# A pipelined attention and expert kernel: row scores seven ticks ahead of key scores instead of eight

## The edit

The row scores of a tick now belong to the key scores seven ticks later. The splits (mx), the turnings (off) and two of the stack loads get other ticks and slots: each split comes one tick later than before, and each turning two slots after its split, where it came four slots after it.

```diff
+LEAD = 7
...
 ATTN_ITEMS = [
-    (0, 0, "stk3"), (0, 3, "off1"), (1, 0, "vp3"), (3, 3, "mx2"), (4, 3, "off2"), (7, 3, "mx3"), (8, 3, "off3"),
+    (0, 0, "stk3"), (1, 0, "vp3"), (0, 3, "mx1"), (1, 1, "off1"), (4, 3, "mx2"), (5, 1, "off2"), (8, 3, "mx3"),
+    (9, 1, "off3"),
 ]
 LATE_ITEMS = [
-    (4, 0, "v-"), (4, 0, "v"), (4, 1, "stk0"), (8, 1, "stk1"), (8, 2, "vp0"), (10, 1, "vp1"), (11, 3, "mx0"),
-    (12, 1, "stk2"), (12, 3, "off0"), (13, 0, "vp2"), (15, 3, "mx1"),
+    (4, 0, "v-"), (4, 0, "v"), (5, 1, "stk0"), (9, 1, "stk1"), (8, 2, "vp0"), (10, 1, "vp1"), (12, 1, "stk2"),
+    (13, 0, "vp2"), (12, 3, "mx0"), (13, 1, "off0"),
 ]
...
     def score(self, tick):
 
-        knd, v = (self.steps, self.u) if tick < 8 else (self.late, self.u + 1)
-        return knd, v, 2 + tick // T if tick < 8 else (tick - 8) // T
+        i = tick + LEAD
+        knd, v = (self.steps, self.u) if i < TICKS else (self.late, self.u + 1)
+        return knd, v, i % TICKS // T, i % T
...
-                n = (b.u + 1) * NJ * TICKS + NJ * (tick - 8) + c
+                n = NJ * (b.u * TICKS + tick + LEAD) + c
...
-                    unit = u + 1 if g < 2 else u
+                    unit = u + 1 if g < 1 else u
                     split_max(unit, g, (unit * NQ + g + 1) * NJ * T)
```

More of the change, by code:

```diff
@@ L168, in slot_step @@
                     if op[0] == "S":
-                        self.users.append(("S", (b.u + 1) * NJ * TICKS + NJ * (tick - 8) + int(op[1])))
+                        self.users.append(("S", NJ * (b.u * TICKS + tick + LEAD) + int(op[1])))
         def item(b, name):
@@ L846, in score_tile @@
             def score_tile(b, tick, c):
-                knd, v, g = b.score(tick)
+                knd, v, g, t = b.score(tick)
                 if not knd:
                     return
-                t = tick % T
-                n = (b.u + 1) * NJ * TICKS + NJ * (tick - 8) + c
+                n = NJ * (b.u * TICKS + tick + LEAD) + c
                 if t == 0 and c == 0:
@@ L1083, in slot_step @@
             def slot_step(b, tick, c):
-                knd, unit, g = b.score(tick)
+                knd, unit, g, t = b.score(tick)
                 if not knd:
                     return
-                t = tick % T
                 keys = (t + 1) * P if knd == "A" else S
-                n = (b.u + 1) * NJ * TICKS + NJ * (tick - 8) + c
+                n = NJ * (b.u * TICKS + tick + LEAD) + c
                 dve.wait_ge(s_full, n + 1)
```

## What the kernel has to compute

```python
h = _layernorm(x) * (1 + ca) + sa
x = x + ga * attn(h)                      # causal, 16 heads
h = _layernorm(x) * (1 + cb) + sb
x = x + gb * ffn(h)

def ffn(x):
    gate_logits = x.mean(axis=1) @ gate_w.T + gate_b
    _, top_idx = top_k(gate_logits, 2)
    gate_weights = softmax(gate_logits)
    expert_outs = [encoder_layer(x, weights[e]) for e in range(4)]   # unmasked attention, MLP
    return einsum("be,ebsd->bsd", gate_weights * mask(top_idx), expert_outs)
```

## Where the time went without the edit

| | before |
|---|---|
| median of 3 runs | 794.21 us |
| the profiled execution | 797.59 us, span 795.5 us |
| TensorE (PE) busy | 709.3 us, 89% |
| VectorE (DVE) busy | 576.7 us, 72% |
| ScalarE (ACT) busy | 491.5 us, 62% |
| GpSimd (POOL) busy | 258.0 us, 32% |
| row maxima, L1091 | 768 reductions, mean 616 ns |
| row scores, L859 | 768 matmuls, mean 366 ns |
| turning of maxima, L916 | 192 transposes, mean 228 ns |

### Profiler output for the unedited kernel

One profiled execution on the slowest core, in us unless ns is written; L12 is line 12 of the kernel. 1 busy time (PEld: TensorE's weight loads), 2 busy tenths in 40 slices (PEclk: granted clock), 3 DMA queues, 4 the chain that ended last, 5 costly groups with the idle time before them and its releaser, 6 DMA issues.

```text
span 795.5 us, 13359 instructions
## 1 busy us (share of the span) xinstructions
PE 709.3 (89%) x4680; PEld 334.2 (42%) x4680; DVE 576.7 (72%) x1352; ACT 491.5 (62%) x994; POOL 258.0 (32%) x470
## 2 busy tenths in 40 slices
PE   5489998998989989989989999999998999999943
PEld 3245554554543332344335344344433533533422
DVE  3377677776879889887986986887887798697111
ACT  3136666666565766776776676667677667667711
POOL 4212234233150160052352332415415233134263
PEclk9669999998999999999999999999999999999977
DMA  3752432716316425523414414324152332140000
GB/s 87 193 155 62 151 98 61 238 39 213 85 46 185 108 68 153 151 64 117 122 42 150 122 46 147 95 71 148 33 164 63 117 84 59 31 124 2 31 20 13
DMA packets 80042, 78.77 MB, mean 99 GB/s; under 512 B 4260, under 2 KB 76644, under 8 KB 79976
## 3 DMA queue, kind: packets, MB, share of 16 engines
q1 hardware_dynamic: 79976, 77.93, 34.0%
HBM read 44.81 MB, written 32.52 MB: 97 GB/s over the span
## 4 chain that ended last, share of the span: by engine, by line
PE 71%; DVE 19%; POOL 3%; DMA 2%; ACT 2%; issue 2%; SPq 1%; POOLq 0%; DVEq 0%; ACTq 0%
PE pv_ps L905 18%; PE shared L859 17%; PE st_ps L879 16%; DVE row_max L1091 8%; PE shared L947 6%; PE shared L959 4%; PE shared L952 3%; PE shared L916 2%; DVE stats L1038 2%; PE shared L941 2%; PE shared L862 1%; DVE max_parts L1102 1%; PE st_ps L882 1%; DVE max_parts L1104 1%; DMA k_scratch<-k_parts 1%
## 5 line engine op out<-in xcount | busy, mean ns | idle before, releaser
L1091 DVE TENSOR_REDUCE row_max<-shared 128x1 f32<-128x512 f32 (+3 forms) x768 | 435.3, 616 | 111.9 <-PE shared L859 57.5
L736 ACT ACTIVATE probs<-st_ps 128x512 f32<-128x512 f32 (+3 forms) x768 | 376.2, 542 | 164.5 <-PE st_ps L879 103.3
L859 PE MATMUL shared<-kstk,qstk 72*128 72x512 bf16 (+3 forms) x768 | 255.9, 366 | 17.8 <-DVE row_max L1091 13.4
L879 PE MATMUL st_ps<-qstk,kstk 75*128 75x512 bf16 (+3 forms) x768 | 259.3, 361 | 8.3 <-ACT probs L736 8.3
L905 PE MATMUL pv_ps<-probs,vpad 128*32 128x512 f32 (+3 forms) x1536 | 187.4, 560 | 0.7 <-ACT probs L736 0.7
L859 PEld LDWEIGHTS shared<-kstk,qstk 72*128 72x128 bf16 x768 | 76.9, 100 | 189.9 <-DVE row_max L1091 95.0
L879 PEld LDWEIGHTS st_ps<-qstk,kstk 75*128 75x128 bf16 x768 | 75.0, 100 | 70.3 <-ACT probs L736 13.4
L638 POOL COPY vpad<-v_sb 128x128 f32<-128x128 f32 x48 | 13.8, 290 | 160.5 <-PE pv_ps L905 160.5
L905 PEld LDWEIGHTS pv_ps<-probs,vpad 128*32 128x32 f32 x1536 | 30.4, 108 | 66.1 <-ACT probs L736 32.7
L862 PE MATMUL shared<-mask_q,id_b 128*128 128x128 bf16 x256 | 57.4, 234 | 0.0
L655 POOL TENSOR_TENSOR q_r<-q_f,q_parts 128x512 f32<-128x512 f32 x11 | 12.8, 1159 | 134.6 <-ACT q_parts L779 134.6
(11 more groups left out here) (142 smaller groups left out, 686.4 us busy)
## 6 DMA issues: line engine op xcount, KB each, us to landing
qstk<-q_scratch SPq DMA_DIRECT2D x48, 288.0 KB
kstk<-k_scratch SPq DMA_DIRECT2D x48, 288.0 KB
q_scratch<-q_parts SPq DMA_DIRECT2D x33, 384.0 KB, 3.9
k_scratch<-k_parts SPq DMA_DIRECT2D x33, 384.0 KB, 4.4
w_post<-in_w_exp SPq DMA_DIRECT2D x8, 579.5 KB, 4.9
rows_post<-in_rows_exp SPq DMA_DIRECT2D x8, 384.0 KB, 4.7
w_in<-in_w_exp SPq DMA_DIRECT2D x8, 193.0 KB, 2.6
q_scratch<-q_parts SPq DMA_DIRECT2D x6, 192.0 KB, 4.3
```

Source lines behind the costliest of these rows:

```text
L736: nc.scalar.activation(probs[:, tick % PBUF, slot, lo:S], st_ps[:, (NJ * tick + slot) % RING, lo:S], ACT.Exp, scale=SCALE).then_inc(exp_do ...
L859: ins = nc.tensor.matmul(dst[:, 0:keys], qstk[0:KROWS, h, t * P:(t + 1) * P], kstk[0:KROWS, h, 0:keys], start=True, stop=(knd == "B"))
L879: ins = nc.tensor.matmul(st_ps[:, i % RING, lo:S], kstk[0:KALL, h, key * P:(key + 1) * P], qstk[0:KALL, h, lo:S], start=True, stop=(b.step ...
L1091: v.tensor_reduce(row_max[:, g % 2, t, c:c + 1], shared[:, use.bank(("S", n)), 0:keys], AX.X, ALU.max)\
```

## Measured

The edit saved 0.9% of the run time.

The changed kernel takes 789.49 us (median of 20 runs, 785.56 to 794.62), the kernel before 796.94 us in the runs beside it: a ratio of 0.991, 95% interval 0.9892 to 0.9928. The direction was right; the gain is half of the 14 us forecast. The profiled execution took 789.27 us, span 787.5 us.

A forecast was written before the change was run, and what follows sets the result against it. TensorE, busy 89% of the span, was taken to bound the kernel. Gains of 11 us (second-stage), 3 us (first-stage) and 2 us (fill), less 2 us of new waits, left 14 us off 794.2: 780 us, range 772 to 791.

The forecast's parts named there:

- loss side: At the closer turns of the row maxima: about 2 us lost to new small TensorE waits.
- GpSimd stretches the split: Fourth head group's split, second-stage units: three of four small VectorE operations take 1.01 to 1.14 us beside GpSimd work.
- The waits counted as gains: TensorE's waits before turning the maxima: 8 second-stage units at 1.4 us give 11 us, half of 5 first-stage places 3 us.
- The closer turn as a loss: Turn two slots after its split, not four: a split of about 1.9 us mostly hides, new waits about 2 us.
- The rival of the prediction: Closer turns catch TensorE waiting at most of 48 splits, 0.5 us each, 24 us against 16: 802 us; slower given 0.09.
- The shorter fill: At the kernel's start: one tick of row scores less, four reductions of 0.62 us, some 2 us gained.

## Looking back

### Why the prediction was wrong by half

The forecast was 14 us faster, the measurement about 7 (789.5 against 796.9 us, ratio 0.991). The main cause of the gain is that one split of row maxima, that of head group 3, no longer meets a string of GpSimd work in the second-stage units; moving that split and its turn (the transposition on TensorE) alone, in the kernel before, took the time to 771.5 us, 24 us faster. What failed is the loss side of the sum: it set 2 us against the gains, for small waits at the closer turns, and nothing for TensorE's clock. The main cause of the missing half is another line of the same change: the split of group 0 was put directly ahead of the gate (the chain of small VectorE operations that picks the experts) in the causal units and the unit behind them, TensorE's waits beside the gate grew, and its clock fell behind them. With the split and turn of group 0 alone moved, the kernel before took 808.3 us, 12.7 us slower.

- **GpSimd stretches the split: right.** In the second-stage units the split of group 3 fell from 3.5 to 1.7 us, and over the kernel TensorE's idle time behind reductions before the turns, 18.4 us, became 4.6 us. Three added GpSimd products beside another split stretched that one from 0.80 to 2.11 us. The Trainium skill, "SBUF — State Buffer", section "Who interferes with whom", says that casts and tensor_scalar in their two-port modes, and VectorE operations with two SBUF inputs, can be held up by GpSimd through a shared port, and that tensor_reduce never is. The traces agree: the split's cast, its tensor_scalar and its tensor_tensor took 1.01 to 1.14 us instead of 0.17, and the maxima's reductions, which read PSUM, kept their 0.69 us beside GpSimd work.
- **The waits counted as gains, 11 us in second-stage and 3 us in first-stage units: right.** Of TensorE's waits before the turns, the eight counted in the second stage, 11.2 us, are gone, and the five counted in the first stage fell from 7.2 to 4.3 us. Two of those remain at 1.27 us each, in two causal units where the split of group 3 still meets GpSimd's work (3.08 us, where it took 2.75).
- **The loss side, 2 us for new waits and nothing for the clock: this step failed.** TensorE's waits for exponentials rose from 8.3 to 17.3 us. Of these 9 us, 3.2 came at ticks 13 and 14 of the four units with a gate: VectorE does the split there, one reduction, then the gate's chain (3.0 us), and ScalarE, which makes the exponentials, stands 2.29 us for the gate's logits where it stood 1.56 (last causal unit). The prediction looked at the waits that the change takes away, not at what stands beside the splits at their new ticks. The causal units and the unit behind them went from 267.7 to 277.8 us, 10.1 us longer, although TensorE's time outside its busy time stayed at 22 us: what grew was its busy time, from 245.6 to 255.7 us, and with it the time at the lower of its two clock levels, 1.2 GHz (half clock), from 20.8 to 41.9 us.
- **The clock also gave something that was not in the sum.** The six full second-stage units went from 383.6 to 367.7 us, 15.9 us. An undisturbed one gained 1.8 us, and four of them had 13.7 us at half clock in the kernel before, which cost 5.9 us (64.97, 64.96, 64.96 and 64.91 us against 63.46). Six extra score products placed inside the 1.58 us wait before a turn there, with the split left where it was, took that half-clock time away and made the kernel before 4 us faster. At the same price, an estimate from these numbers, the 21.1 us more of half clock in the causal stretch are about 9 of its 10.1 us.
- **That the wait brings the low clock** is shown by adding work. Six extra products at tick 14 of the causal units, inside the wait behind the gate, took the changed kernel from 789.5 to 777.2 us and the half-clock time in this stretch from 41.9 to 12.0 us; the same products at tick 5 left 39.9 us of it, and the kernel took 794.8 us. The split put behind the gate instead gave 782.3 us. The fall does not follow every such wait: beside the gate it came behind none of four in the kernel before, where the waits add up to 1.1 to 1.4 us, and behind each of four in the changed one, where they add up to 1.5 to 2.1; with the change at a lead of eight ticks it came behind two of four, at 1.1 to 1.9. The Trainium skill, "TensorE: Matmul & The Clock Gate", section "What's actually happening", says that TensorE runs at 1.2 or 2.4 GHz by how busy it has lately been. The pair of kernels with added work agrees.
- **The closer turn as a loss: wrong sign in the second-stage units.** With the turns back at four slots the changed kernel took 794.9 us, and a second-stage unit 62.66 instead of 61.66 us. The rival of the prediction, a slower kernel through the close turns at 802 us, was looking at a part that helps there.
- **The shorter fill, 2 us: right.** The changed kernel reaches its first exponential 2.1 us earlier than the kernel before. Against the changed kernel with its lead put back to eight ticks it is 1.5 us earlier, and its last unit is 1.1 us longer.

Not settled: how the 18 us between the change and its one good line divide. The group 0 line alone is worth 12.7 us in the kernel before, which suggests that most of it is that, but does not show it. The shorter lead may have a share: with the whole change at a lead of eight ticks, runs scattered from 774.7 to 790.5 us. So may the close turn of group 3 in two causal units, where TensorE still waits 1.27 us and 10.2 us of low clock follow; this was not tried alone.

### What to carry to other kernels

When items of a tick schedule move, list for every moved item what it now stands beside on its own engine, not only which wait it leaves: here one line was worth 24 us and another cost 13. A wait of TensorE can cost twice, once as idle time and again by the clock that may fall behind it, so read the granted clock of each stage before summing waits. An engine that is seen waiting a lot need not be what costs time: ScalarE waited 46 us for the turns, and with the turns put back it waited 6.7 us and the kernel was 5 us slower. Undo such a part alone before you blame it.

### What the hardware showed that was not expected

- Useless TensorE work made the kernel faster: six repeated products in each of three causal units, 777.2 against 789.5 us. In the last causal unit the clock went from 0.89 to 1.00 and the unit from 58.1 to 52.5 us.
- A wait does not always bring the low clock. In the kernel before, the same 1.58 us wait stood in the second-stage units; one undisturbed unit ran at full clock through it, and four ran 3.4 us each at the lower level and took 1.5 us longer. The executions of one program scatter with the granted clock: the changed kernel had a mean clock of 0.949 at 785.6 us and 0.937 at 794.6 us.
- A 0.17 us VectorE operation on 16 columns took up to 1.2 us beside a GpSimd operation of 1.16 us, and ended as that one ended; reductions out of PSUM beside the same GpSimd work were not slowed.
